# Edges of a graph attention layer: supersteps of 128 edges in place of 256

## The chip, the cores and the metric

The kernel runs on one core of a Trainium2 chip. The metric is the time of one execution on the device, in microseconds (us). TensorE (PE) multiplies matrices into PSUM; VectorE (DVE) and ScalarE (ACT) work on tiles in SBUF and PSUM; GpSimd (POOL) and SyncE (SP) here mostly issue DMA transfers. Each engine has its own instruction queue and meets the others through semaphores.

## The reference

x has 6250 nodes of 256 features. There are 100,000 edges, sorted by destination. With LN for a layer norm:

```
h     = LN(x) @ W, as [6250, 8 heads, 32]
alpha = leaky_relu(a_src[src] + a_dst[dst], 0.2)          # per edge and head
amax  = segment_max(alpha, dst)
ex    = exp(alpha - amax[dst])
out   = segment_sum(h[src] * ex / segment_sum(ex, dst)[dst], dst)
x     = x + LN(elu(out + bias + LN(x)))
x     = x + ffn(LN(x))                 # 8 experts, top 1, capacity 977
```

a_src and a_dst are products of h with the attention vectors, per head. The change concerns alpha to the segment sum, and what prepares it.

## The kernel before, in words

There are three stages that follow one another. The first normalises x, projects it and stores a table in DRAM with one row of 264 floats per node: per head 32 values and a_src. While it does so it counts the edges of each block of 128 destination nodes (49 blocks) and from that makes a schedule. The second, the edge stage, is the one that the change is about. The third finishes the nodes and runs the expert layers.

**Tiles, supersteps, batches.** A tile is 128 edges, one to a partition. A superstep is SUB tiles (2, so STEP = 256 edges) that all belong to one block of nodes; a block's last superstep is partly empty. A batch is UN supersteps (6), so NJ = SUB x UN = 12 tiles. The number of supersteps is fixed for the worst case, NSTEP = (E + NB x (STEP - 1)) // STEP with NB = 49 blocks, and NBATCH is that over UN, rounded up. The schedule, made in lines 423 to 465, says for every superstep which edge it starts at and which block it belongs to; it is written to DRAM and read back into `etab`, `btab` (block numbers, read into registers) and `bbase` (block number times 128, on every partition). Supersteps past the end point at padding edges.

**One batch** goes through these steps.
- SP loads the first edge of each superstep into registers (L539) and issues one edge load per superstep (L556).
- POOL issues one indirect DMA per tile (L570), which gathers 128 rows of the table into G. G holds four batches (PH). POOL waits until the sums of four batches ago have read the slot.
- ACT copies a_src out of G (L587), makes ten of the twelve one-hot matrices of destinations (L620, L628) and their float copies (L634), and copies a_dst of each superstep's block (L612, L613), which it finds by a register.
- DVE and PE make a running maximum over a batch's edges (scan L788, turned by PE) and then a maximum for each node and superstep (node_max L688 on PE, L835 to L826 on DVE), carried from superstep to superstep by L864 and L871.
- PE spreads a_dst and the maximum back to the edges (`spread`, L652); DVE makes alpha less its maximum (L768 to L783); ACT takes exp (L591, L592); DVE weighs the gathered rows in three parts of four tiles (`weigh`, L890).
- PE multiplies each tile's one-hot matrix with its weighted rows (`total`, L703). The two tiles of a superstep add up in PSUM, in one of two banks in turn. DVE then adds the bank to the block's rows of `acc` (`accumulate`, L918), which it finds by a register. Where a batch goes on with a block that a former one began, DVE first rescales that block (L905).

**The order** is written out by hand. `slots` takes for each engine a list of pairs (lag, step): in slot s the engine performs each step for batch s - lag, in the order of the list. So DVE's list of one slot touches four batches, and what it does for each is spread over four slots. Four slots form the body of a hardware loop (L71), and the rest before and behind it is straight code.

**The waits around an accumulate.** Before an accumulate DVE waits for the one before to be done (`d_acc`), and for the sum (`p_agg`); each wait is a queue instruction of its own. Before a sum PE waits for the weighing, and for the accumulate that last read the bank:

```
wait_for(pe, d_acc, UN * t + u - 1)                              # total, L700
wait_for(dve, d_acc, UN * t + u)                                 # accumulate, L913
dve.wait_ge(p_agg, NQ * t + (u + 1) * NQ // UN)                  # L915
a = acc[:, bass.ds(b[u] * ROW, ROW)]
dve.tensor_tensor(a, a, bAG[u % 2][:, 0:ROW], ALU.add).then_inc(d_acc, 1)
```

`total` works in NQ = 6 pieces a batch, of PW = 2 tiles, and POOL's wait for a free slot of G goes by the same pieces. `blocks` (L897) loads a batch's block numbers into DVE's registers.

Of the kernel before, what the change touches and what calls it, by code (L numbers as in the profile page):

```python
# [17 lines left out]
P = 128  # L18
F32 = mybir.dt.float32
I32 = mybir.dt.int32  # L20
BF16 = mybir.dt.bfloat16
# [4 lines left out]
HEADS, HC = 8, 32  # L26
GC = HC + 1
SUB = 2
STEP = SUB * P
UN = 6  # L30
NJ = SUB * UN
NA = 10
NQ = 6
PW = NJ // NQ
# [45 lines left out]
def build(nc, x, ed, dstp, W, att_s, att_d, bias, ln_s, ln_b, gate_w, gate_b, w1, b1, w2, b2, out):  # L80
# [10 lines left out]
    NBATCH = -(-NSTEP // UN)  # L91
    TS = 4 * P
    RW = 8
    assert NBATCH * UN <= TS and D == HEADS * HC
# [16 lines left out]
    with ExitStack() as ctx:  # L111
# [28 lines left out]
        with ExitStack() as c1:  # L140
# [28 lines left out]
            df = sb1("df", [P, NB])  # L169
            sid = sb1("sid", [P, 4], I32)  # L170
            sidf = sb1("sidf", [P, 4])
            ge = sb1("ge", [P, 4, NB])
            gd = sb1("gd", [P, 4, NB])
            bs = sb1("bs", [P, 4])
            fs = sb1("fs", [P, 4])
            es = sb1("es", [P, 4])
            esi = sb1("esi", [P, 4], I32)
            bsi = sb1("bsi", [P, 4], I32)
            bsf = sb1("bsf", [P, 4])

# [62 lines left out]
            def _(pool):  # L243
# [3 lines left out]
                          allow_small_or_imprecise_dtypes=True).then_inc(s_const, 1)  # L247
                pool.iota(sid[:, :], [[1, 4]], base=0, channel_multiplier=4).then_inc(s_const, 1)
                pool.memset(ident[:, :], 0.0).then_inc(s_const, 1)
# [76 lines left out]
            def _(dve):  # L326
# [124 lines left out]
                dve.wait_ge(link, 18)  # L451
                dve.tensor_reduce(bs[:, :], ge[:, :, :], AX_X, ALU.add).then_inc(link, 1)
                dve.tensor_tensor(gd[:, :, :], ge[:, :, :], df[:, :].unsqueeze(1).to_broadcast([P, 4, NB]),
                                  ALU.mult).then_inc(link, 1)
                dve.wait_ge(link, 20)
                dve.tensor_reduce(fs[:, :], gd[:, :, :], AX_X, ALU.add).then_inc(link, 1)
                dve.tensor_scalar(bsf[:, :], bs[:, :], float(NB - 1), None, ALU.min).then_inc(link, 1)
                dve.wait_ge(link, 22)
                dve.scalar_tensor_tensor(es[:, :], sidf[:, :], float(STEP), fs[:, :], ALU.mult, ALU.add).then_inc(link, 1)
                dve.tensor_copy(bsi[:, :], bsf[:, :]).then_inc(link, 1)  # L460
                dve.wait_ge(link, 24)
                dve.tensor_scalar(esi[:, :], es[:, :], float(E), None, ALU.min).then_inc(link, 1)
                dve.tensor_scalar(bsf[:, :], bsf[:, :], float(P), None, ALU.mult).then_inc(link, 1)
                dve.wait_ge(link, 26)
                dve.engine_nop().then_inc(s_sch, 1)
# [4 lines left out]
        with ExitStack() as c2:  # L470
# [3 lines left out]
            def sem2(name):  # L474
# [17 lines left out]
            identb = sb2("identb", [P, P], BF16)  # L492
            adr = sb2("adr", [P, NB * HEADS])
# [3 lines left out]
            cm = sb2("cm", [P, UN, HEADS])  # L497
            zb = sb2("zb", [P, UN, HEADS])
            zc = sb2("zc", [P, HEADS, H1])
            blk = sb2("blk", [P, TS])  # L500
            mk5f = sb2("mk5", [P, HEADS * H1 + 1])
# [21 lines left out]
                sem2("d_" + n) for n in "tab pre drel mk oh scan lm mk5 c mp al msg sc acc".split())  # L523
            N_C, N_AL, N_LM, N_MP = 10, 4, 5, 4
            NW = 3
# [116 lines left out]
            def _(pe):  # L642
# [48 lines left out]
                def total(q):  # L691
# [16 lines left out]
                slots(pe, NBATCH, PH, [  # L708
                    (0, turn), (1, node_max), (2, total(0)), (0, turn_max), (2, total(1)), (2, total(2)), (0, turn_oh(0)), (0, turn_oh(1)),
                    (2, total(3)), (1, spread), (2, total(4)), (2, total(5))])  # L710

            @block.vector
            def _(dve):
# [97 lines left out]
                def node_max_part(i):  # L811
                    def f(t, r, n):
                        m = mfv[:, :, 1:H1].rearrange("p h u -> p u h")
                        hi, mid, lo = (dmb[:, r % 2, k, :, HEADS:2 * HEADS] for k in range(3))
                        if i == 0:
                            dve.wait_ge(d_c, N_C * t + 8)
# [33 lines left out]
                def with_adst(t, r, n):  # L850
                    dve.wait_ge(d_c, N_C * t + 4)
                    dve.wait_ge(a_d, t + 1)
                    dve.tensor_tensor(zb[:, :, :], cm[:, :, :], adu[:, r % 2],
                                      ALU.add).then_inc(d_c, 1)

                def leaky(t, r, n):
                    dve.wait_ge(d_c, N_C * t + 5)
                    dve.scalar_tensor_tensor(zc[:, :, 1:H1].rearrange("p h u -> p u h"), zb[:, :, :], SLOPE, zb[:, :, :],
                                             ALU.mult, ALU.max).then_inc(d_c, 1)

                def running(t, r, n):
                    dve.wait_ge(d_c, N_C * t + 6)
                    dve.wait_ge(d_mk5, t + 1)
# [4 lines left out]
                def final(t, r, n):  # L868
                    dve.wait_ge(d_c, N_C * t + 7)
                    wait_for(dve, d_mp, N_MP * t)  # L870
# [4 lines left out]
                def before(t, r, n):  # L875
                    dve.wait_ge(d_c, N_C * t + 7)
                    dve.tensor_tensor(mold[:, :], mx[:, r % 2, :, 0], mk5[:, :, 1], ALU.add).then_inc(d_c, 1)

                def change(t, r, n):
                    dve.wait_ge(d_c, N_C * t + 9)  # L880
                    wait_for(dve, a_so, t - 1)
# [25 lines left out]
                def accumulate(us):  # L907
# [351 lines left out]
        with ExitStack() as c4:  # L1259
# [225 lines left out]
```

## Time and profile before

| | |
|---|---|
| time, median of 3 runs | 2060.32 us (2059.7 to 2062.3) |
| profiled execution, its own time | 2057.35 us |
| its span, first to last instruction | 2055.6 us |
| PE, DVE, ACT, POOL busy, share of the span | 68%, 65%, 47%, 57% |
| mean granted clock of TensorE | 0.82 of full speed |
| edge stage, first gather to last accumulate | 127.5 to 1309.1 us |

The span is about 2 us less than the execution's own time, since the latter also holds what lies before the first and after the last instruction. Busy shares are means over all three stages. In the rows further down the first number of a timeline row is the start in us from the span's start, and the second the duration. "L918" is line 918 of the kernel. In square brackets stands how long the engine was idle before the instruction and what ended the wait; "issue" means that no wait is seen in the profile. Instructions of one engine can overlap, so that the distance from start to start is often less than a duration.

### The profile page before, as it was taken

The page shows a single profiled execution, that of the slowest core. Times are in us where ns is not written, and L with a number is a line of the kernel's source. Part 1 is how long each engine was busy: PE and PEld are TensorE (multiplying, and loading weights), DVE is VectorE, ACT ScalarE, POOL GpSimd, SP SyncE. Part 2 cuts the span into 40 slices and gives each one's busy share as a digit, 9 for nine tenths or more (in the row PEclk, how much of TensorE's full clock was granted, in tenths as well). Part 3 has the DMA queues.
Part 4 walks back from the last instruction along what each step waited for, and adds up shares of the span by engine and source line. Part 5 has one row for each costly group of instructions (what it writes and reads, how often), then busy time and mean ns, then how long its engine had stood idle before and what let it go on. Part 6 is the DMA issues. An engine that isn't in the chain of part 4 may idle for free. (4 is left out here: it accounts for less than half of the span.)

```text
span 2055.6 us, 44300 instructions
## 1 busy us (share of the span) xinstructions
PE 1407.2 (68%) x10476; PEld 1037.1 (50%) x10476; DVE 1326.6 (65%) x4342; ACT 956.2 (47%) x2875; POOL 1165.0 (57%) x1237
## 2 busy tenths in 40 slices
PE   3735776777767777777776756302900999999997
PEld 2424555555555555555555535201900666666665
DVE  7925777777777677776777755799930344544444
ACT  2425656656666566665666635244850221112221
POOL 2047777777777777777777762478235323323222
PEclk9956788888888888888888877755555999999999
DMA  6534444444444444444444586100523222222200
GB/s 219 191 88 110 112 110 111 108 109 110 110 110 110 110 110 109 109 109 110 110 110 110 104 80 59 49 0 20 194 87 108 85 74 92 88 88 95 78 14 6
DMA packets 167065, 201.04 MB, mean 98 GB/s; under 512 B 85656, under 2 KB 128137, under 8 KB 166808
## 3 DMA queue, kind: packets, MB, share of 16 engines
q0 software_dynamic: 51488, 136.05, 26.8%
q1 hardware_dynamic: 115032, 63.14, 10.5%
q14 instruction: 112, 0.92, 0.1%
q10 hardware_dynamic: 416, 0.66, 0.1%
q8 instruction: 17, 0.28, 0.1%
HBM read 164.54 MB, written 42.38 MB: 101 GB/s over the span
## 5 line engine op out<-in xcount | busy, mean ns | idle before, releaser
L570 POOL DMA_INDIRECT G<-table,ei x888 | 846.1, 953 | 293.4 <-issue 228.1
L703 PE MATMUL bank<-G,oh 128*128 128x264 f32 x1776 | 606.0, 491 | 153.4 <-DVE G L890 149.0
L703 PEld LDWEIGHTS bank<-G,oh 128*128 128x128 f32 x1776 | 400.3, 242 | 251.4 <-issue 165.6
L918 DVE TENSOR_TENSOR acc<-acc,bank 128x264 f32 x444 | 188.8, 425 | 178.3 <-PE bank L703 144.3
L1391 ACT ACTIVATE G<-bank,b1s 128x465 f32<-128x465 f32 (+1 forms) x128 | 85.6, 669 | 425.3 <-PE bank L1364 425.3
L890 DVE TENSOR_TENSOR G<-G,bank 128x1024 f32<-128x1024 f32 x222 | 268.9, 1211 | 0.4 <-ACT bank L591 0.4
L620 ACT ACTIVATE dist<-iota_n,drel 128x128 bf16<-128x128 f32 x740 | 223.6, 387 | 0.0
L587 ACT COPY scm<-G 128x96 f32<-128x96 f32 x74 | 26.7, 361 | 334.2 <-DMA G<-table,ei 334.2
L1330 POOL DMA_INDIRECT x_sb<-xres,ti x64 | 65.8, 1028 | 192.0 <-issue 141.7
L1338 POOL DMA_INDIRECT out<-ohT,ti x64 | 67.7, 1057 | 147.8 <-DVE ohT L1454 140.0
L604 ACT COPY ohT<-bank 128x768 bf16<-128x768 bf16 x148 | 110.7, 799 | 47.4 <-PE bank L672 47.0
L661 PE MATMUL bank<-ident,scm 128*96 128x128 f32 x74 | 22.5, 304 | 154.0 <-ACT scm L587 113.1
L1411 DVE COPY oh<-bank 128x512 f32<-128x512 f32 x32 | 20.7, 686 | 161.7 <-PE bank L1354 161.6
L652 PE MATMUL bank<-dmb,ohT 128*128 128x16 bf16 x2664 | 78.3, 169 | 54.9 <-DVE dmb L826 51.2
L652 PEld LDWEIGHTS bank<-dmb,ohT 128*128 128x128 bf16 x2664 | 71.8, 96 | 84.9 <-DVE dmb L826 56.7
L1375 PE MATMUL bank<-acc,G 128*128 128x256 f32 (+1 forms) x512 | 112.6, 381 | 1.4 <-ACT G L1391 1.3
L1375 PE MATMUL bank<-w2f,G 128*128 128x256 f32 (+1 forms) x512 | 112.6, 381 | 0.6 <-ACT G L1391 0.5
L1117 PE MATMUL bank<-ident,oh 128*128 128x128 f32 x98 | 33.2, 442 | 115.1 <-DVE oh L1197 115.1
L1364 PE MATMUL bank<-oh,w1f 128*128 128x512 f32 (+1 forms) x256 | 108.3, 582 | 0.8 <-DVE oh L1411 0.8
L634 ACT CAST oh<-ohT 128x1536 f32<-128x1536 bf16 x74 | 107.7, 1456 | 0.0
L1364 PE MATMUL bank<-oh,acc 128*128 128x512 f32 (+1 forms) x256 | 106.2, 573 | 0.0
L1375 PEld LDWEIGHTS bank<-acc,G 128*128 128x128 f32 (+1 forms) x512 | 94.1, 185 | 18.9 <-issue 2.0
(230 smaller groups left out, 2682.8 us busy)
## 6 DMA issues: line engine op xcount, KB each, us to landing
G<-table,ei POOLq DMA_INDIRECT x888
xbuf<-G SPq DMA_DIRECT2D x32, 258.0 KB, 2.5
acc<-xbuf SPq DMA_DIRECT2D x16, 516.0 KB, 8.9
acc<-in_L_ffn_w SPq DMA_DIRECT2D x8, 1024.0 KB, 7.6
ei<-in_ed SPq DMA_DIRECT2D x444, 4.0 KB
table<-hrow SPq DMA_DIRECT2D x49, 132.0 KB, 1.8
xres<-x_sb SPq DMA_DIRECT2D x7, 896.0 KB
x_sb<-in_x SPq DMA_DIRECT2D x4, 1536.0 KB, 15.7
```

Of the source, the lines that this page charges most:

```text
L570: pool.indirect_dma_start(G[:, r, j * ROW:(j + 1) * ROW], None, table, bass.IndirectOffsetOnAxis(ei[:, r, j, 0:1], 0)).then_inc(s_g[r], 16)
L604: act.copy(ohTb[:, r % 2, half * NH:(half + 1) * NH, :].rearrange("p j e -> p (j e)"), bOHb[half]).then_inc(a_oh, 1)
L620: o = act.activation(dist[:, i, :], iota_n[:, :], ACT.Abs, scale=-1.0, bias=drel[:, r % 2, NJ - NA + i:NJ - NA + i + 1])
L634: act.copy(oh[:, r % 2], ohb[:, r % 2]).then_inc(a_f32, 1)
L652: mm = pe.matmul(bDE[:, j * 16:j * 16 + 16], ohTb[:, r % 2, j, :], dmb[:, r % 2, i, j // SUB, :], start=(i == 0), stop=(i == 2))
L703: mm = pe.matmul(bAG[u % 2][:, 0:ROW], oh[:, r % 2, j, :], G[:, r, j * ROW:(j + 1) * ROW], start=(s == 0), stop=(s == SUB - 1))
L890: dve.tensor_tensor(g[:, :, 0:HC], g[:, :, 0:HC], e.unsqueeze(2).to_broadcast([P, WJ * HEADS, HC]), ALU.mult).then_inc(d_msg, 1)
L918: dve.tensor_tensor(a, a, bAG[u % 2][:, 0:ROW], ALU.add).then_inc(d_acc, 1)
L1338: pool.indirect_dma_start(out, bass.IndirectOffsetOnAxis(ti[0:pm, r, m:m + 1], 0), yo[r % 2][0:pm, m, :], None, bounds_check=N - 1, oob_is ...
L1364: mm = pe.matmul(bank[2 + c % 4][:, 0:used[r % 2]], w1s[r // 2][:, k, c * P:(c + 1) * P], xT[r % 2][:, k, 0:used[r % 2]], start=(k == 0), ...
L1375: mm = pe.matmul(bank[6 + m % 2][0:pm, 0:D], h1[r % 2][:, c, m * P:m * P + pm], w2s[r // 2][:, c, :], start=(c == 0), stop=(c == FC - 1))
L1391: act.activation(h1[r % 2][:, c, 0:used[r % 2]], bank[2 + c % 4][:, 0:used[r % 2]], ACT.Relu, bias=b1s[:, bass.ds(e * FC + c, 1)]).then_in ...
```

## The change

STEP becomes 128: a superstep is one tile, a batch has twelve supersteps, still of twelve tiles. The number of batches follows from the same formula. Every tile's sum is a piece of its own (NQ = 12), leaves PSUM by an accumulate of its own, and the two banks go in turn from tile to tile. The maximum over a superstep's two tiles (`of_superstep`, L848) is gone. Tables and registers go by superstep and so have twelve entries a batch. To find room, the two schedule tables share one tensor, some tiles lie in others that are idle then, and `blk` is bfloat16. In DVE's list four accumulates (8 to 11) are done a slot later than the other eight; in the old list it was two of six.

```diff
-SUB = 2
+SUB = 1
-UN = 6
+UN = 12
-NQ = 6
+NQ = 12
-    TS = 4 * P
-    RW = 8
+    TC = 7
+    TS = TC * P
+    RW = 16
-        etab = sb("etab", [1, NBATCH * RW], I32)
-        btab = sb("btab", [1, NBATCH * RW], I32)
+        tabs = sb("tabs", [33, NBATCH * RW], I32)
+        etab, btab = tabs[0:1, :], tabs[32:33, :]
...
-                for q in range(4):
+                for q in range(TC):
                     dve.tensor_scalar(ge[:, q, :], csi[:, :], sidf[:, q:q + 1], None, ALU.is_le).then_inc(link, 1)
...
-            blk = sb2("blk", [P, TS])
+            blk = sb2("blk", [P, TS], BF16)
...
                 slots(pe, NBATCH, PH, [
-                    (0, turn), (1, node_max), (2, total(0)), (0, turn_max), (2, total(1)), (2, total(2)), (0, turn_oh(0)), (0, turn_oh(1)),
-                    (2, total(3)), (1, spread), (2, total(4)), (2, total(5))])
+                    (0, turn), (1, node_max), (2, total(0)), (2, total(1)), (0, turn_max), (2, total(2)), (2, total(3)), (2, total(4)),
+                    (2, total(5)), (0, turn_oh(0)), (0, turn_oh(1)), (2, total(6)), (2, total(7)), (1, spread), (2, total(8)),
+                    (2, total(9)), (2, total(10)), (2, total(11))])
...
-                def of_superstep(t, r, n):
-                    dve.wait_ge(d_c, N_C * t + 3)
-                    dve.tensor_reduce(cm[:, :, :], cand[:, :, :].rearrange("p (u s) h -> p u h s", s=SUB), AX_X, ALU.max).then_inc(d_c, 1)
...
                 slots(dve, NBATCH, PH, [
-                    (0, edge_marks), (3, accumulate([4])), (0, scan_marks), (2, with_dst), (2, alpha), (0, one_hot(0)),
-                    (2, less_max), (3, accumulate([5])), (2, bounded), (2, blocks), (0, one_hot(1)),
-                    (1, presence), (2, weigh(0)), (2, rescale), (0, scan), (1, candidates), (1, of_superstep),
-                    (1, with_adst), (2, weigh(1)), (0, last_marks), (1, leaky), (2, accumulate([0])), (1, running), (0, last_max),
-                    (2, accumulate([1])), (1, final), (0, last_max_part(0)), (1, before), (1, node_max_part(0)), (2, weigh(2)),
-                    (0, last_max_part(1)), (1, change), (1, node_max_part(1)), (2, accumulate([2])), (0, last_max_part(2)),
-                    (1, node_max_part(2)), (0, last_max_part(3)), (1, node_max_part(3)), (2, accumulate([3]))])
+                    (0, edge_marks), (3, accumulate([8])), (0, scan_marks), (2, with_dst), (3, accumulate([9])), (2, alpha),
+                    (0, one_hot(0)), (2, less_max), (3, accumulate([10])), (2, bounded), (3, accumulate([11])), (2, blocks), (0, one_hot(1)),
+                    (1, presence), (2, weigh(0)), (2, rescale), (0, scan), (1, candidates),
+                    (1, with_adst), (2, weigh(1)), (2, accumulate([0])), (0, last_marks), (1, leaky), (2, accumulate([1])), (1, running),
+                    (0, last_max), (2, accumulate([2])), (1, final), (0, last_max_part(0)), (1, before), (2, weigh(2)), (2, accumulate([3])),
+                    (1, node_max_part(0)), (0, last_max_part(1)), (1, change), (2, accumulate([4])), (1, node_max_part(1)), (2, accumulate([5])),
+                    (0, last_max_part(2)), (1, node_max_part(2)), (2, accumulate([6])), (0, last_max_part(3)), (1, node_max_part(3)),
+                    (2, accumulate([7]))])
...
-            b2s = c4.enter_context(nc.sbuf_tensor("b2s", [P, NX * D], F32))
+            b2s = xf[:, 6 * MT * D:6 * MT * D + NX * D]
```

In this list edge_marks is L735 and L738, scan_marks L746, with_dst L768, alpha L773, one_hot L759, less_max L777, bounded L783, presence L835 to L839, candidates L843, with_adst L853, last_marks L751, leaky L858, running L864, last_max L793, final L871, before L877, change L882, last_max_part L801 to L807, and node_max_part L818 to L826.

## Rows read from the trace of the kernel before

**Rows 1.** The page: busy us, share of the span and instructions of each engine.
```profile
PE 1407.2 (68%) x10476; PEld 1037.1 (50%) x10476; DVE 1326.6 (65%) x4342; ACT 956.2 (47%) x2875; POOL 1165.0 (57%) x1237
```

**Rows 2.** Timeline of GpSimd, first gather to the first wait (start, duration, idle before).
```profile
127.47 1.04 POOL L570 DMA_INDIRECT G<-table,ei  x1 [11.46 <-DMA ei<-in_ed]
...
1212.92 0.95 POOL L570 DMA_INDIRECT G<-table,ei  x1 [0.30 <-issue]
1219.56 0.95 POOL L570 DMA_INDIRECT G<-table,ei  x1 [5.69 <-PE bank L703]
```

**Rows 3.** Waits, 400 to 1000 us: total us, times, longest.
```profile
ACT scm L587 <- DMA G<-table,ei: 157.5, 40, 5.2
...
DVE nl L735 <- issue: 29.1, 10, 3.4
```

**Rows 4.** Timeline of VectorE, one loop end and one slot.
```profile
746.45 0.18 DVE L735 TENSOR_TENSOR nl<-ei 128x24 f32<-128x24 int32 x1 [3.27 <-issue]
...
747.26 0.43 DVE L918 TENSOR_TENSOR acc<-acc,bank 128x264 f32 x1 [0.41 <-issue]
...
759.61 0.20 DVE L826 TENSOR_TENSOR dmb<-mxr,dmb 128x48 bf16<-128x48 f32 x1
...
760.39 0.17 DVE L735 TENSOR_TENSOR nl<-ei 128x24 f32<-128x24 int32 x1
...
762.23 0.43 DVE L918 TENSOR_TENSOR acc<-acc,bank 128x264 f32 x1 [1.58 <-PE bank L703]
...
763.78 0.43 DVE L918 TENSOR_TENSOR acc<-acc,bank 128x264 f32 x1
...
765.08 0.16 DVE L835 TENSOR_SCALAR t<-bank 128x12 f32<-128x12 f32 x1
...
768.94 0.46 DVE L751 TENSOR_SCALAR lmb<-nl,is_last_p 128x12 bf16<-128x12 f32 x1
...
769.19 0.42 DVE L918 TENSOR_TENSOR acc<-acc,bank 128x264 f32 x1
...
770.09 0.43 DVE L918 TENSOR_TENSOR acc<-acc,bank 128x264 f32 x1
...
770.91 1.21 DVE L890 TENSOR_TENSOR G<-G,bank 128x1024 f32<-128x1024 f32 x1
...
773.37 0.20 DVE L826 TENSOR_TENSOR dmb<-mxr,dmb 128x48 bf16<-128x48 f32 x1
773.80 0.43 DVE L918 TENSOR_TENSOR acc<-acc,bank 128x264 f32 x1 [0.23 <-issue]
```

**Rows 5.** Timeline of TensorE, same slot; two records to a tile.
```profile
760.86 2.03 PE L703 MATMUL bank<-G,oh 128*128 128x264 f32 x8
...
766.67 1.15 PE L703 MATMUL bank<-G,oh 128*128 128x264 f32 x4 [2.25 <-DVE G L890]
```

**Rows 6.** Groups by line and shape, 400 to 1000 us: busy us, mean ns, idle.
```profile
L788 DVE TENSOR_TENSOR_SCAN fm<-mT,bank 96x128 f32<-96x128 f32 x40 | 16.3, 408 | 0.0
...
L871 DVE TENSOR_TENSOR_SCAN mf<-mk,mx 128x56 f32<-128x56 f32 x40 | 10.7, 268 | 0.0
...
L848 DVE TENSOR_REDUCE cm<-cand 128x48 f32<-128x96 f32 x40 | 10.2, 254 | 1.4
```

**Rows 7.** Queue instructions of L539 and L556: ns min/median/max.
```profile
L539 DVEq TENSOR_LOAD <-btab x66: 803/812/833, 203.4 to 1187.1; - x66
...
L556 SPq DMA_DIRECT2D ei<-in_ed x444: 332/333/2479, 122.2 to 1199.0; - x148
```

**Rows 8.** Timeline of VectorE, the loop's first slot and the stage's end.
```profile
199.62 0.18 DVE L735 TENSOR_TENSOR nl<-ei 128x24 f32<-128x24 int32 x1
...
1282.35 0.43 DVE L918 TENSOR_TENSOR acc<-acc,bank 128x264 f32 x1
...
1308.65 0.43 DVE L918 TENSOR_TENSOR acc<-acc,bank 128x264 f32 x1 [0.46 <-PE bank L703]
```

**Rows 9.** Busy us of L703 in a stretch: PE, PEld, granted clock, DMA share, GB/s.
```profile
767.70:771.40 3.70, 3.65 (x9) 2.13 (x8) 0.54 0.38 107
```

More of the change, by code:

```diff
@@ L169, in build @@
             df = sb1("df", [P, NB])
[L170 to L179, printed above, removed]
+            sid = sb1("sid", [P, TC], I32)
+            sidf = sb1("sidf", [P, TC])
+            ge, gd = (ohT[:, :, :, :].rearrange("p a b c -> p (a b c)")[:, 1024 + i * 512:1024 + i * 512 + TC * NB]
+                      .rearrange("p (q n) -> p q n", q=TC) for i in range(2))
+            bs = sb1("bs", [P, TC])
+            fs = sb1("fs", [P, TC])
+            es = sb1("es", [P, TC])
+            esi = sb1("esi", [P, TC], I32)
+            bsi = sb1("bsi", [P, TC], I32)
+            bsf = sb1("bsf", [P, TC])
             XCH = 4
@@ L247, in _ @@
                           allow_small_or_imprecise_dtypes=True).then_inc(s_const, 1)
-                pool.iota(sid[:, :], [[1, 4]], base=0, channel_multiplier=4).then_inc(s_const, 1)
+                pool.iota(sid[:, :], [[1, TC]], base=0, channel_multiplier=TC).then_inc(s_const, 1)
                 pool.memset(ident[:, :], 0.0).then_inc(s_const, 1)
@@ L448, in _ @@
                 dve.tensor_tensor(df[:, 0:NB - 1], fb[:, 1:NB], fb[:, 0:NB - 1], ALU.subtract).then_inc(link, 1)
-                for q in range(4):
+                for q in range(TC):
                     dve.tensor_scalar(ge[:, q, :], csi[:, :], sidf[:, q:q + 1], None, ALU.is_le).then_inc(link, 1)
-                dve.wait_ge(link, 18)
+                dve.wait_ge(link, 21)
                 dve.tensor_reduce(bs[:, :], ge[:, :, :], AX_X, ALU.add).then_inc(link, 1)
-                dve.tensor_tensor(gd[:, :, :], ge[:, :, :], df[:, :].unsqueeze(1).to_broadcast([P, 4, NB]),
+                dve.tensor_tensor(gd[:, :, :], ge[:, :, :], df[:, :].unsqueeze(1).to_broadcast([P, TC, NB]),
                                   ALU.mult).then_inc(link, 1)
-                dve.wait_ge(link, 20)
+                dve.wait_ge(link, 23)
                 dve.tensor_reduce(fs[:, :], gd[:, :, :], AX_X, ALU.add).then_inc(link, 1)
                 dve.tensor_scalar(bsf[:, :], bs[:, :], float(NB - 1), None, ALU.min).then_inc(link, 1)
-                dve.wait_ge(link, 22)
+                dve.wait_ge(link, 25)
                 dve.scalar_tensor_tensor(es[:, :], sidf[:, :], float(STEP), fs[:, :], ALU.mult, ALU.add).then_inc(link, 1)
                 dve.tensor_copy(bsi[:, :], bsf[:, :]).then_inc(link, 1)
-                dve.wait_ge(link, 24)
+                dve.wait_ge(link, 27)
                 dve.tensor_scalar(esi[:, :], es[:, :], float(E), None, ALU.min).then_inc(link, 1)
                 dve.tensor_scalar(bsf[:, :], bsf[:, :], float(P), None, ALU.mult).then_inc(link, 1)
-                dve.wait_ge(link, 26)
+                dve.wait_ge(link, 29)
                 dve.engine_nop().then_inc(s_sch, 1)
@@ L492, in build @@
             identb = sb2("identb", [P, P], BF16)
-            adr = sb2("adr", [P, NB * HEADS])
+            adr = oh[:, :, :, :].rearrange("p a b c -> p (a b c)")[:, 0:NB * HEADS]
             adb = sb2("adb", [P, 3, NB * HEADS], BF16)
@@ L496, in build @@
             cand = sb2("cand", [P, NJ, HEADS])
-            cm = sb2("cm", [P, UN, HEADS])
             zb = sb2("zb", [P, UN, HEADS])
             zc = sb2("zc", [P, HEADS, H1])
-            blk = sb2("blk", [P, TS])
+            blk = sb2("blk", [P, TS], BF16)
             mk5f = sb2("mk5", [P, HEADS * H1 + 1])
@@ L523, in build @@
                 sem2("d_" + n) for n in "tab pre drel mk oh scan lm mk5 c mp al msg sc acc".split())
-            N_C, N_AL, N_LM, N_MP = 10, 4, 5, 4
+            N_C, N_AL, N_LM, N_MP = 9, 4, 5, 4
             NW = 3
@@ L815, in f @@
                         if i == 0:
-                            dve.wait_ge(d_c, N_C * t + 8)
+                            dve.wait_ge(d_c, N_C * t + 7)
                             wait_for(dve, p_de, t - 1)
@@ L844, in candidates, with with_adst @@
                                       ALU.add).then_inc(d_c, 1)
-                def of_superstep(t, r, n):
+                def with_adst(t, r, n):
                     dve.wait_ge(d_c, N_C * t + 3)
-                    dve.tensor_reduce(cm[:, :, :], cand[:, :, :].rearrange("p (u s) h -> p u h s", s=SUB), AX_X, ALU.max).then_inc(d_c, 1)
-                def with_adst(t, r, n):
-                    dve.wait_ge(d_c, N_C * t + 4)
                     dve.wait_ge(a_d, t + 1)
-                    dve.tensor_tensor(zb[:, :, :], cm[:, :, :], adu[:, r % 2],
+                    dve.tensor_tensor(zb[:, :, :], cand[:, :, :], adu[:, r % 2],
                                       ALU.add).then_inc(d_c, 1)
                 def leaky(t, r, n):
-                    dve.wait_ge(d_c, N_C * t + 5)
+                    dve.wait_ge(d_c, N_C * t + 4)
                     dve.scalar_tensor_tensor(zc[:, :, 1:H1].rearrange("p h u -> p u h"), zb[:, :, :], SLOPE, zb[:, :, :],
@@ L861, in running @@
                 def running(t, r, n):
-                    dve.wait_ge(d_c, N_C * t + 6)
+                    dve.wait_ge(d_c, N_C * t + 5)
                     dve.wait_ge(d_mk5, t + 1)
@@ L868, in final @@
                 def final(t, r, n):
-                    dve.wait_ge(d_c, N_C * t + 7)
+                    dve.wait_ge(d_c, N_C * t + 6)
                     wait_for(dve, d_mp, N_MP * t)
@@ L875, in before @@
                 def before(t, r, n):
-                    dve.wait_ge(d_c, N_C * t + 7)
+                    dve.wait_ge(d_c, N_C * t + 6)
                     dve.tensor_tensor(mold[:, :], mx[:, r % 2, :, 0], mk5[:, :, 1], ALU.add).then_inc(d_c, 1)
                 def change(t, r, n):
-                    dve.wait_ge(d_c, N_C * t + 9)
+                    dve.wait_ge(d_c, N_C * t + 8)
                     wait_for(dve, a_so, t - 1)
```

## The prediction

> **What bounds the kernel now.** I read the page first. Busy shares of 57 to 68% [rows 1] name no engine: they are means over three stages. The change touches the second, the edge stage, from the first gather at 127 us to the last accumulate at 1309 us, so every later view is of that stretch.
>
> The timeline of GpSimd comes next. The gathers start at 127.47 and the last undisturbed one is at 1212.92 [rows 2]: 72 batches of twelve, 863 intervals, so 1085.45 / 863 = 1.258 us each and 15.09 us a batch. A gather is 0.95 us of work and 0.30 us until the next can issue, and the gap is 0.30 whether the page puts it down to issue or to a wait on TensorE: GpSimd never really waits until 1213. The waits view agrees from the other side: ScalarE's copy of the logits waits for a gather in all 40 batches, 157.5 us together [rows 3]. So the stage is paced by the gather issue, 15.09 us a batch.
>
> What is next? VectorE, and it is close. In the timeline of one slot (one pass of VectorE's list, which touches four batches) the last node-max piece L826 stands at 759.61 and again at 773.37 [rows 4]: 13.76 us for a slot with little gather wait in it. Every fourth slot VectorE also sits 3.27 us idle before L735 at the loop's end (10 times, 29.1 us, in the waits view) [rows 3, 4]. Part of that comes back, because TensorE runs ahead meanwhile: the first accumulate then follows L735 after 0.81 us (747.26 - 746.45) instead of 1.84 (762.23 - 760.39). So the branch costs 3.27 - 1.03 = 2.24 us, 0.56 a slot. VectorE's own pace is 13.76 + 0.56 = 14.3 us against 15.09 for the gathers. It has 0.8 us to spare, no more.
>
> **The change part by part.**
>
> *Batches.* STEP 256 gives (100000 + 49 x 255) // 256 = 439 supersteps, 74 batches; STEP 128 gives 829, 70 batches. Gathers go from 888 to 840. While gathers pace the stage, 48 x 1.258 = 60 us go.
>
> *Six more accumulates a batch.* This is the term that decides. An accumulate is 425 ns or so, and its neighbour starts 0.35 us later; but two accumulates cannot follow each other at that pitch. Each waits on VectorE's own queue for the one before to be finished, then for its PSUM sum, then forms its address. Where both sums were ready, with two short instructions between, the pitch is 770.09 - 769.19 = 0.90 us [rows 4]. Twelve at 0.90 are 10.8 us of serial chain. Work between two of them is free only up to 0.55 us, and where the new list has less, VectorE stalls. So I walk the new list through one slot.
>
> First part, L826 to L835. Before: 765.08 - 759.61 = 5.47. The first accumulate here waits for spread and then two tiles, at 762.23, so +2.62 after L826. TensorE does four tiles in 2.03 us at full clock [rows 5], 0.51 each; one tile fewer puts the new accumulate 8 at +2.11. Accumulate 9 comes 0.90 later, +3.01. Accumulate 10 has alpha, a one-hot and less_max ahead of it: the five instructions between the old pair took 763.78 - 762.23 = 1.55, plus 0.35 for accumulate 9 and 0.1 that 9 waits, so +4.1. Accumulate 11 has one instruction ahead, so the full pitch: +5.0. From there to L835, as before, 765.08 - 763.78 = 1.30: +6.3. **0.85 us more.**
>
> Second part, L835 to the next L826. Before: 773.37 - 765.08 = 8.29. The first accumulate stood at 769.19 - 765.08 = 4.11; L848 is gone (0.26) [rows 6] and L751 and L858 now follow it (769.19 - 768.94 = 0.25): +3.6. Accumulate 1 at +4.5, 2 at +5.4, each one pitch on. From there to the third weighing 770.91 - 770.09 = 0.82, the weighing 1.2: accumulate 3 at +7.4. (Wider operands: a scan is 268 ns on 56 elements and 408 on 128 [rows 6], so 0.09 more on 104. The node-max piece of 0.1 that moves out pays for it.) Accumulates 4, 5, 6 have one to three pieces of 0.1 to 0.2 us between them, less than 0.55: one pitch each, +8.3, +9.2, +10.1. Two pieces later L826, +10.6. Accumulate 7 follows L826 by 0.43 as the old one did (773.80 - 773.37). **2.3 us more.** TensorE stays just ahead in this walk: a sum needs its bank freed by the accumulate two before (1.8 us at 0.90 a pitch), and a tile plus both hand-overs is less than that at full clock.
>
> A slot is then 6.3 + 10.6 = 16.9 us. The branch: accumulate 8 would follow L735 by 1.84 - 0.51 = 1.33, so the idle 3.27 gives back only 0.52 and costs 2.75, 0.69 a slot. 17.6 us.
>
> *Register loads.* VectorE and ScalarE load twelve registers, not six. VectorE's load of six is 812 ns [rows 7], just ahead of the second one-hot, on the path. Between 0 (one fixed trip) and 0.8 us (price by register); the row is one size and can't separate them. I take the middle, 0.4. Slot: **18.0 us.** From below: six adds at their 0.35 us, nothing stalled, L848 gone, 0.3 for wider operands and 0.5 of the old wait for two tiles given back: 13.76 + 2.1 - 0.26 + 0.3 - 0.5 = 15.4, with the branch 16.1.
>
> The Trainium skill ("Runtime: NRT & Kernel Launch", Instruction fetch mechanics) prices a register load from HBM at about 200 ns per register. The trace's six in 812 ns, out of SBUF, are below that, 135 ns each if proportional. By the page's price six more would be 1.2 us and the slot 18.8, an estimate the sum doesn't use.
>
> *Hidden parts.* ScalarE's twelve more small copies: even if all its 956 us [rows 1] lay in the edge stage, that is 12.9 a batch, and 18 leaves 5 us for them; if late they hold up spread. SyncE issues twelve loads a batch instead of six at 333 ns [rows 7], 2 us more of a queue that waits most of the time. GpSimd waits twelve times, not six; these waits show no gap today [rows 2], and with VectorE slower GpSimd has time in hand. TensorE's work per tile is the same. The tables alias others; no cost inside the loop.
>
> *Before the loop.* Six more issues before the first gather (2 us), three more compares, wider reductions and a longer table to broadcast: between 2 and 7 us, I take 4.5, nearest to the issues' own row.
>
> *Sum.* The loop starts with slot 4, L735 at 199.62 [rows 8]. After: 4.5 later for the start and 2 for accumulates in slots 2 and 3. Loop: 64 slots (4 to 67) x 18.0 = 1152. Slots 68 and 69 are outside it, no branch: 2 x 17.3 = 34.6. Then three partial slots: before, from the add at 1282.35 (next slot 0.35 later, 1282.7) to the end of 1308.65 + 0.43 = 1309.1: 26.4; by the walk 5.5 more, 31.9. End: 199.6 + 6.5 + 1152 + 34.6 + 31.9 = 1424.6 against 1309.1: **+115.5**. The later stages see nothing of it. The profiled execution took 2057.35 (span 2055.6), 3 us under the median of 2060.32, inside the runs' spread. 2057.35 + 115.5 = **2173 us**.
>
> **Rivals.**
>
> *A. The gathers still pace.* Then 60 us go, 4.5 and 5.5 come back: 2057 - 60 + 10 = 2007. For it: rows 2 today. Against: VectorE would have to take six more accumulates into 0.8 us of slack plus its 1.58 us wait for two tiles, and 0.35 alone times six is 2.1. Chance 0.07.
>
> *B. Faster or even: VectorE paces, but accumulates cost only their engine time.* Place: the chain from accumulate to accumulate. If the queue's part of the 0.90 pitch overlaps better in the denser list, the slot is 16.1: 66 slots x 1.9 less than the forecast is 125, so 2048. It decides at a slot near 16.2, where the time is 2054; below that the four batches saved weigh more. For it: VectorE's long weighings let its queue run ahead. Against: 0.90 was measured in such a place. Chance 0.16.
>
> *C. Slower still: TensorE's clock.* In 767.70 to 771.40 the matmuls of the sums ran at a granted 0.54, mostly its lower level 1.2 GHz, after 2.25 us idle [rows 5, 9]; at that rate one tile is 0.9. If these half-rate stretches reach accumulates 4 to 7, two hand-overs and a tile pass 1.8 us, 0.8 a slot, and the register load at its full 0.8 adds 0.4: 19.2, 66 x 1.2 = 79 more, 2252. The Trainium skill ("TensorE: Matmul & The Clock Gate", A second HAM failure mode: psum-queue depth-cycling) says that small idles between matmul groups that cycle through PSUM banks make the clock swing. The new order has twelve such groups for six. Chance 0.2.
>
> That the batches do not become 70 can't be: the count is arithmetic on constants.
>
> **How the numbers follow.** Forecast 0.55, A 0.07, B 0.16, C 0.2; 0.02 for what I haven't seen. About 0.2% (4 us) is what a measurement of this kernel can tell from no change. Faster takes A and half of B: 0.15; same a small slice of B: 0.02; slower 0.83. The forecast's own range: the pitch is good to 0.05, about eight of them count, 0.4 a slot; the load is good to 0.4; together some 0.7, 46 us, so 2127 to 2219. For 8 in 10 it reaches into B and C: 2055 to 2245.
>
> **What would show it.** Right: the gathers no longer at even 1.25 us but waiting for TensorE's sums in most batches; L918 to L918 near 0.9 us in the stretch of accumulates 3 to 7; L735 to L735 near 17.3 within the loop. The register load's row shows its price. Wrong: an even row of gathers (A), pitches well under 0.9 (B), or L918 waiting long for L703 with granted clock near 0.5 (C).

## The result, and the profile after

The changed kernel took **2176.89 us** (median; 2173.62 to 2181.74) against 2061.12 us for the kernel before on the same chip: ratio 1.0564, 95% interval 1.0538 to 1.059. That is 5.6% slower, 4 us above the 2173 forecast. Four batches and 48 gathers fewer bought nothing; the edge stage became longer by about the predicted amount.

The page of the changed kernel: span, busy times, the slices of the granted clock, and the groups of the gather and the accumulate, which is now L915.

```profile
span 2180.0 us, 49087 instructions
...
PE 1494.1 (69%) x10032; PEld 999.7 (46%) x10032; DVE 1467.6 (67%) x4531; ACT 1003.1 (46%) x3591; POOL 1129.1 (52%) x1189
...
PEclk9867786777776788877777677665555699999999
...
L570 POOL DMA_INDIRECT G<-table,ei x840 | 809.3, 963 | 444.3 <-PE bank L703 265.4
...
L915 DVE TENSOR_TENSOR acc<-acc,bank 128x264 f32 x840 | 359.2, 428 | 212.3 <-PE bank L703 129.7
```

The busy shares differ by one to five points from [rows 1] and don't show what happened. The waits between 400 and 1000 us do (engine, line, what it waited for: us in total, times, longest): one line of the kernel before, then four of the changed kernel.

```profile
POOL G L570 <- PE bank L703: 24.4, 80, 0.3
```

```profile
POOL G L570 <- PE bank L703: 133.2, 173, 3.9
...
DVE acc L915 <- PE bank L703: 52.0, 90, 1.6
DVE acc L915 <- issue: 32.4, 124, 0.6
...
DVE nl L736 <- issue: 24.8, 9, 2.9
```

In the kernel before none of these waits is longer than the 0.3 us that always lie between two gathers [rows 2]. Now they reach 3.9 us: before 46 of the 404 gathers in this stretch the gap is over 0.35 us and ends with a sum, 94 us together. ScalarE's wait for a gather, the first line of [rows 3], has gone. The gathers no longer pace the stage. That VectorE's list does, with the accumulates in it, is what e1 and e3 below show. Here is VectorE's timeline from accumulate 3 of a slot on (start, duration, idle before it and what ended the wait); the lines answer to the accumulates of [rows 4].

```profile
792.14 0.16 DVE L836 TENSOR_SCALAR t<-bank 128x12 f32<-128x12 f32 x1
...
799.67 0.41 DVE L915 TENSOR_TENSOR acc<-acc,bank 128x264 f32 x1
...
800.52 0.43 DVE L915 TENSOR_TENSOR acc<-acc,bank 128x264 f32 x1
...
801.38 0.43 DVE L915 TENSOR_TENSOR acc<-acc,bank 128x264 f32 x1 [0.20 <-issue]
...
802.26 0.43 DVE L915 TENSOR_TENSOR acc<-acc,bank 128x264 f32 x1 [0.21 <-PE bank L703]
...
802.78 0.25 DVE L827 TENSOR_TENSOR dmb<-mxr,dmb 128x96 bf16<-128x96 f32 x1
803.11 0.43 DVE L915 TENSOR_TENSOR acc<-acc,bank 128x264 f32 x1
```

Accumulates 3 to 7 start 0.85, 0.86, 0.88 and 0.85 us apart, although each has only 0.43 us of work. (The one at 802.26, accumulate 6, waits a little for its sum.) This slot's second part (L836 to L827, before L835 to L826) is 802.78 - 792.14 = 10.64 us.

One thing in the trace was not in the forecast's sum. In 16 of the 70 slots the second part took about 12.3 us. Such a slot (its L836 is at 664.58) on TensorE, and then the same lines of the slot above:

```profile
666.19 2.12 PE L703 MATMUL bank<-G,oh 128*128 128x264 f32 x4 [2.54 <-DVE G L887]
...
672.62 1.25 PE L703 MATMUL bank<-G,oh 128*128 128x264 f32 x2 [0.69 <-DVE acc L915]
673.66 1.49 PE L672 MATMUL bank<-identb,ohT 128*128 128x128 bf16 x12
674.94 2.08 PE L703 MATMUL bank<-G,oh 128*128 128x264 f32 x4
```

```profile
800.14 0.71 PE L703 MATMUL bank<-G,oh 128*128 128x264 f32 x2 [1.24 <-DVE acc L915]
800.69 0.83 PE L672 MATMUL bank<-identb,ohT 128*128 128x128 bf16 x12
801.36 1.22 PE L703 MATMUL bank<-G,oh 128*128 128x264 f32 x4
```

The windows of both slots (stretch: length, busy PE, then granted clock, DMA share, GB/s):

```profile
668.00:671.00 3.00, 2.77 (x7) 0.50 0.16 45
671.00:673.00 2.00, 1.31 (x3) 0.50 0.45 120
673.00:676.00 3.00, 3.00 (x17) 0.50 0.35 100
```

```profile
792.20:796.00 3.80, 2.25 (x5) 0.50 0.33 66
796.00:799.00 3.00, 2.38 (x7) 0.79 0.27 66
799.00:801.00 2.00, 0.86 (x8) 1.00 0.34 108
```

Both slots have a spell at 1.2 GHz (granted 0.50). In the usual slot it has ended before L672, the turn of the one-hots (twelve transposes between the sums of tiles 5 and 6). In the 12.3 us slot it covers the turn, which then takes 1.49 us for 0.83 with the sums around it stretched too. Accumulate 6 waits for sum 6, which stands behind the turn. In the 12.3 us slot:

```profile
676.38 0.43 DVE L915 TENSOR_TENSOR acc<-acc,bank 128x264 f32 x1 [1.60 <-PE bank L703]
```

The two go together everywhere: in each of the 16 slots the turn took 1.48 or 1.49 us, and in every other slot, but for those in which the stage fills, 0.83.

### The profile page after: what moved, and what is told of

Its sections match the earlier page's. It is cut to its first block and busy times, and to the rows that moved or that the text cites. A ratio compares the mean times of both kernels' runs of the same rounds, so it can differ in the third digit from the quotient of the medians.

```text
span 2180.0 us, 49087 instructions
## 1 busy us (share of the span) xinstructions
PE 1494.1 (69%) x10032; PEld 999.7 (46%) x10032; DVE 1467.6 (67%) x4531; ACT 1003.1 (46%) x3591; POOL 1129.1 (52%) x1189
## 5 line engine op out<-in xcount | busy, mean ns | idle before, releaser
L570 POOL DMA_INDIRECT G<-table,ei x840 | 809.3, 963 | 444.3 <-PE bank L703 265.4
L703 PE MATMUL bank<-G,oh 128*128 128x264 f32 x1680 | 701.4, 546 | 314.3 <-DVE G L887 168.5
L703 PEld LDWEIGHTS bank<-G,oh 128*128 128x128 f32 x1680 | 353.6, 249 | 564.6 <-DVE acc L915 335.2
L915 DVE TENSOR_TENSOR acc<-acc,bank 128x264 f32 x840 | 359.2, 428 | 212.3 <-PE bank L703 129.7
L887 DVE TENSOR_TENSOR G<-G,bank 128x1024 f32<-128x1024 f32 x210 | 254.5, 1212 | 0.5 <-issue 0.5
L620 ACT ACTIVATE dist<-iota_n,drel 128x128 bf16<-128x128 f32 x700 | 211.4, 387 | 0.0
L591 ACT ACTIVATE bank<-a 128x96 f32<-128x96 f32 x70 | 17.8, 254 | 337.2 <-DVE a L784 280.9
L613 ACT COPY dmb<-adb 128x24 bf16 x840 | 172.8, 206 | 0.0
L612 ACT COPY adu<-adst 128x8 f32 x840 | 161.6, 192 | 0.1
L1373 PEld LDWEIGHTS bank<-w2f,G 128*128 128x128 f32 (+1 forms) x512 | 94.1, 185 | 17.5 <-issue 2.0
```

The costliest lines, as they stand in the source:

```text
L570: pool.indirect_dma_start(G[:, r, j * ROW:(j + 1) * ROW], None, table, bass.IndirectOffsetOnAxis(ei[:, r, j, 0:1], 0)).then_inc(s_g[r], 16)
L612: act.copy(adu[:, r % 2, u, :], adst[:, bass.ds(b[u] * HEADS, HEADS)])
L613: o = act.copy(dmb[:, r % 2, :, u, 0:HEADS], adb[:, :, bass.ds(b[u] * HEADS, HEADS)])
L620: o = act.activation(dist[:, i, :], iota_n[:, :], ACT.Abs, scale=-1.0, bias=drel[:, r % 2, NJ - NA + i:NJ - NA + i + 1])
L703: mm = pe.matmul(bAG[u % 2][:, 0:ROW], oh[:, r % 2, j, :], G[:, r, j * ROW:(j + 1) * ROW], start=(s == 0), stop=(s == SUB - 1))
L887: dve.tensor_tensor(g[:, :, 0:HC], g[:, :, 0:HC], e.unsqueeze(2).to_broadcast([P, WJ * HEADS, HC]), ALU.mult).then_inc(d_msg, 1)
```

## The experiments

**e1, half the adds.** Accumulates of even tiles are left out, so half of the sum is missing. TensorE's matmuls, the gathers and the other DMAs stay; TensorE's wait for an accumulate goes with the accumulate, so only the sums of odd tiles wait for one.

```diff
 for u in us:
+    if u % 2 == 0:
+        continue
```

> The changed kernel without the accumulates of the even tiles, so half of the sum is left out; everything else (twelve one-tile sums, twelve registers, twelve edge loads, 70 batches) stays. Theory (the chain from accumulate to accumulate on VectorE's queue sets the slot): six links of 0.86 us go, of which some 3 us a slot were not hidden; VectorE's slot falls to about 14.4 us, under the gathers' 15.06, and the gathers pace again: 840 x 1.258 us, about 2005 us, 1995 to 2025. Rival (the cost is in what comes with supersteps of one tile: wider node-max operands, longer register loads, more small copies and edge loads): the time stays above 2120.

Measured 2003.71 us, ratio 0.9732 (0.9712 to 0.9751), as the chain's theory said. GpSimd of this kernel:

```profile
699.61 0.95 POOL L570 DMA_INDIRECT G<-table,ei  x1 [0.30 <-issue]
700.87 0.94 POOL L570 DMA_INDIRECT G<-table,ei  x1 [0.30 <-issue]
```

The even row of [rows 2] is back, with 840 gathers instead of 888. So the six added accumulates, with the waits that hang on them, are what holds up the gathers; the rest of the change doesn't do it by itself.

**e3a and e3b, is it the add's work or its waits?** In the kernel before, each add is cut into two of 132 columns. In e3a both halves carry both waits, in e3b only the first does.

```diff
+for i in range(2):   # e3a: the two waits stand inside, e3b: ahead of the loop
+    a = acc[:, bass.ds(b[u] * ROW + i * (ROW // 2), ROW // 2)]
+    dve.tensor_tensor(a, a, bAG[u % 2][:, i * (ROW // 2):(i + 1) * (ROW // 2)], ALU.add).then_inc(d_acc, 1)
```

> The kernel before, with every accumulate cut into two of 132 columns, each with both waits of its own: twelve accumulates a batch with nothing else of the change (six registers, sums of two tiles, 74 batches). Theory (the chain): a half of some 0.29 us plus 0.43 of queue is a pitch of 0.72; less the 0.14 by which the first half is shorter, 0.58 x 6 = 3.5 us a slot on VectorE's 14.3, so 17.8 against 15.09: 70 slots x 2.7, +190, about 2250, 2200 to 2300. Rival (an accumulate costs its engine time only): 0.2 us each, 15.5 a slot, +30, about 2090, as in the run without the waits.

> The same cut into two halves, but the second half follows the first without waits of its own (other columns, same sum): twelve adds on the engine, six links in the chain. Theory (the chain): only the engine's 0.2 us for each further half and its address, 1.2 us a slot on 14.3, so 15.5 against 15.09: +30, about 2090, 2061 to 2115. Rival (the number of adds counts, not the waits between them): the same as with the waits, above 2180.

e3a took 2227.88 us (1.0821, 1.0799 to 1.0842), e3b 2062.14 (1.0018, 1.0005 to 1.003). Timeline of VectorE, two halves in e3a and two in e3b (there one row, x2):

```profile
759.22 0.28 DVE L919 TENSOR_TENSOR acc<-acc,bank 128x132 f32 x1
759.86 0.29 DVE L919 TENSOR_TENSOR acc<-acc,bank 128x132 f32 x1 [0.36 <-DVE acc L919]
```

```profile
759.96 0.49 DVE L919 TENSOR_TENSOR acc<-acc,bank 128x132 f32 x2
```

The same bytes and as many adds; 166 us between them. In e3a the second half starts 0.64 us after the first, 0.36 of it idle; in e3b two halves end within 0.49. The price of a further accumulate is that it waits for the one before it, with the queue instructions that carry the waits, and not its columns. (e3b's 2062 alone says less: its gathers still follow each other every 1.25 us, so it shows only that VectorE's 0.8 us to spare were enough. The two rows above show the price.)

**e2, one wait carrier less.** Each accumulate issues two short queue instructions (`own`), each to carry one wait. The first is dropped, so its wait stays with the next.

```diff
 wait_for(dve, d_acc, UN * t + u)
-own(dve, gate_dve)
 dve.wait_ge(p_agg, NQ * t + (u + 1) * NQ // UN)
```

> The changed kernel, with one queue instruction fewer before each accumulate: the wait for the accumulate before and the wait for the sum share one carrier. Theory (the queue's steps between one accumulate's end and the next one's start are part of the chain): the pitch falls from 0.86 to about 0.77 us; some eight of twelve pitches in a slot lie at the floor, so 0.7 us a slot over 66 slots, 46 us: about 2130, 2110 to 2150. Rival (the pitch is made by TensorE's sums and bank hand-overs, or by the engine's own work): within 10 us of 2177.

A miss: 2174.65 us (1.0568, 1.055 to 1.0585), no gain that can be told from noise. Accumulates 6 and 7 of a long slot:

```profile
801.80 0.43 DVE L914 TENSOR_TENSOR acc<-acc,bank 128x264 f32 x1 [1.60 <-PE bank L703]
802.55 0.43 DVE L914 TENSOR_TENSOR acc<-acc,bank 128x264 f32 x1
```

The pitch did fall, 0.86 to 0.76 us, and the first part's median from 6.29 to 5.98. But the second part's went only from 10.80 to 10.71, and it exceeded 11.5 us in 31 slots instead of 16. So the accumulates were not the only chain there. The one that runs through TensorE (accumulate 3, sum 5, the turn, sum 6, accumulate 6) took over, and the next runs take that apart. Part of the loss is the clock: in all 31 long slots the turn took 1.48 or 1.49 us.

**e9, the turn earlier**, and **e10, the same with e2's edit.**

```diff
-(2, total(5)), (0, turn_oh(0)), (0, turn_oh(1)), (2, total(6)),
+(0, turn_oh(0)), (0, turn_oh(1)), (2, total(5)), (2, total(6)),
```

> The changed kernel with TensorE's twelve one-hot transposes one place earlier, ahead of the sum of tile 5 instead of behind it; TensorE waits 1.25 us for an accumulate there. Theory (a second chain, accumulate 3, sum 5, transposes, sum 6, accumulate 6, 2.6 us at full clock and 4.2 at half, sets the slot where the clock is at half): the 16 of 70 slots whose second part takes 12.3 us lose some 1.4 us each, the others stay at three pitches of 0.86: -22, about 2155, 2140 to 2168. Rival (the pitch of the accumulates alone sets the slot): within 6 us of 2177.

> The same place of the transposes, and one carrier for both waits of an accumulate, as in the run that gained nothing. Theory (both chains were level, so the shorter pitch only moved the wait to TensorE): now three pitches of 0.76 count, 0.3 less in 39 slots, and the 31 slots at half clock lose some 1.4: -12 and -43 from 2175, about 2120, 2105 to 2140. Rival (the pitch never mattered): as the run with the transposes alone, or 2175.

e9 took 2167.44 us (1.0509, 1.0488 to 1.0531): clear of the changed kernel's interval and just inside the expectation, though the gain is 9 us and not 22. No slot is above 11.5 us any more, though the turn is still at half rate in many: it now runs while TensorE would otherwise wait for accumulate 3. e10 took 2119.46 (1.0276, 1.0258 to 1.0293), as expected. The carrier that gave nothing in e2 gives 48 us here. That is two chains in parallel: shortening one alone bought 2 or 9 us, both together 57.

**e11, the twelve register loads later** (`blocks`, the load that VectorE does for its twelve accumulate addresses, behind the first weighing; the second one-hot ahead of accumulate 11), on e10.

```diff
-(3, accumulate([10])), (2, bounded), (3, accumulate([11])), (2, blocks), (0, one_hot(1)),
-(1, presence), (2, weigh(0)), (2, rescale),
+(3, accumulate([10])), (2, bounded), (0, one_hot(1)), (3, accumulate([11])),
+(1, presence), (2, weigh(0)), (2, blocks), (2, rescale),
```

> As the run before it, and the load of twelve registers moved behind the first weighing, with the one-hot between accumulates 10 and 11. Theory (the load's 0.85 us lies on VectorE's path to the node maximum): the first part of a slot falls from 5.9 to about 5.5 us, where TensorE's node_max then holds it: -30, about 2090, 2070 to 2110. Rival (node_max holds it already): no change from the run before it.

A miss: 2144.57 us (1.0404, 1.0386 to 1.0423), slower than e10. The first part fell as expected, 5.99 to 5.29, but the second rose from 10.38 to 11.71. TensorE's timeline in such a slot:

```profile
814.64 1.49 PE L672 MATMUL bank<-identb,ohT 128*128 128x128 bf16 x12
815.92 2.64 PE L703 MATMUL bank<-G,oh 128*128 128x264 f32 x6
```

Of 70 turns 64 took above 1 us, and 52 of them 1.48 or 1.49. Either the clock does this, or the moved one-hot sends TensorE's work late.

**e12 and e13, matmuls into the idle stretch.** TensorE gets fourteen matmuls that nobody reads, behind the node-max transposes: on e11 (e12), and on the changed kernel alone (e13).

```diff
+def warm(t, r, n):
+    wait_for(pe, d_acc, UN * t - 1)
+    for _ in range(14):
+        pe.matmul(bAG[0][:, 0:P], identb[:, :], identb[:, :], start=True, stop=True)
-(1, node_max), (2, total(0)),
+(1, node_max), (2, warm), (2, total(0)),
```

> The kernel of e11 with fourteen extra 128x128 matmuls on TensorE, whose products nobody reads, in the gap between the node-max transposes and the sum of tile 0, held until accumulate 10 so that they fill the end of that gap. Theory (e11 lost its gain to TensorE's clock: idle before the sum of tile 0, at half rate through the turn of the one-hots and the sums of tiles 5 to 7, which stand on the chain of accumulates): the second part of the slot falls from 11.6 to about 10.3 us, 66 slots x 1.2 = about 80 us less, so about 2065 us (2055 to 2095), and the turn of the one-hots reads about 0.8 us where it read 1.49. Rival (the clock is not it; the moved one-hot itself sends TensorE's work late, and more matmuls can only cost): 2144 us or more.

> The changed kernel with the same fourteen extra matmuls and nothing else. Theory (the 16 slots of 70 whose second part took 12.3 us in place of 10.8 are those in which TensorE came to the sum of tile 0 at half rate and stayed there): those slots go, 16 x 1.5 = 24 us, so about 2153 us (2140 to 2168). Rival (not the clock): 2177 us or more.

Both missed, e13 by its sign: 2114.8 us (1.0259, 1.0241 to 1.0276), 30 us less than e11 where 80 were expected, and 2226.15 (1.0801, 1.0783 to 1.0819). The accumulate that they waited for was long done, so they ran at once and left idle behind them: 1.66 us in the usual slot of e13. Windows of one slot of e13:

```profile
849.90:854.00 4.10, 3.34 (x56) 1.00 0.51 103
854.00:855.00 1.00, 0.00 (x0) 0.86 0.61 139
855.00:860.00 5.00, 4.62 (x10) 0.50 0.22 56
860.00:864.70 4.70, 4.01 (x18) 0.50 0.42 115
```

The clock falls in the idle as before, but the spell lasts to 864.7 and takes in the turn (862.62). Slots above 11.5 us: 49 of 70. Of the 15 slots in which that idle was only about 0.5 us, 13 are not among them. The edit had moved the spell, not removed it.

**e14 and e15, the idle filled.** The same on e11 and on the changed kernel, but with fourteen matmuls at once and fourteen when VectorE's presence (L836 of the changed kernel) is done; e14 has twelve more ahead of the sum of tile 2.

```diff
+def busy(m, late=False):
+    def f(t, r, n):
+        if late:
+            pe.wait_ge(d_c, N_C * t + 1)
+        pe.wait_ge(a_oh, 2 * t + 1)
+        for _ in range(m):
+            pe.matmul(bOH[0][:, 0:P], identb[:, :], identb[:, :], start=True, stop=True)
+    return f
-(1, node_max), (2, total(0)), (2, total(1)), (0, turn_max), (2, total(2)),
+(1, node_max), (1, busy(14)), (1, busy(14, True)), (2, total(0)), (2, total(1)), (0, turn_max),
+(1, busy(12)), (2, total(2)),     # busy(12) in e14 only
```

> The kernel of e11 with forty extra 128x128 matmuls a slot on TensorE, whose products nobody reads and which fill the two idle stretches around the sum of tile 0: fourteen at once behind the node-max transposes, fourteen when VectorE's presence is done, twelve ahead of the sum of tile 2. At either rate they end before the sum they stand in front of is due. (The extra matmuls of e12 and e13 ran at once and left 0.9 and 1.66 us of idle behind them; this is the same question with the idle gone.) Theory (one spell at half rate in each slot, begun by the idle around the sum of tile 0, costs where it reaches the turn of the one-hots): no such spell outside the slots with the branch, the turn reads 0.83 us, the second part of the slot falls from 11.6 us to about 10.4, 66 slots x 1.2 = 80 us less than e11: about 2065 us (2050 to 2090). Rival (the moved one-hot itself sends TensorE's work late and its clock follows from that): 2110 us or more.

> The changed kernel with the twenty-eight extra matmuls of e14 around VectorE's presence and nothing else. Theory (16 of 70 slots take 12.3 us in place of 10.8 because the half-rate spell reaches the turn of the one-hots): the spell no longer begins in the slots without the branch, most of the 16 go, 10 to 16 x 1.5 = 15 to 24 us less, about 2156 us (2140 to 2168). Rival (filling one idle only moves the start of the spell to a later one, as e13 did, and then it falls on the turn more often): 2185 us or more.

e14 took 2080.82 us (1.0102, 1.0085 to 1.0119): 64 us less than e11 for forty extra matmuls a slot. Its TensorE timeline, and the windows of that slot:

```profile
771.81 1.72 PE L714 MATMUL bank<-identb 128*128 128x128 bf16 x28
773.74 1.15 PE L703 MATMUL bank<-G,oh 128*128 128x264 f32 x4 [0.20 <-DVE G L897]
...
778.82 0.83 PE L672 MATMUL bank<-identb,ohT 128*128 128x128 bf16 x12
```

```profile
773.70:776.00 2.30, 2.10 (x17) 1.00 0.51 122
776.00:780.00 4.00, 2.81 (x18) 1.00 0.28 77
```

No slot is above 11.5 us (46 in e11), the second part's median is 10.48, and 69 of 70 turns took 0.83. TensorE was given more to do, the order is e11's, and the loss is more than gone, 39 us under e10: the clock's theory stands and its rival falls. (The first part is 0.04 longer than e11's.)

e15 took 2169.73 (1.0535, 1.0515 to 1.0555), 7 us less than the changed kernel, with intervals that overlap, and just outside the 2168 I allowed. The slots without a spell on the turn got shorter (10.55 for 10.80), but those with one became 21. Windows of such a slot:

```profile
784.00:789.00 5.00, 4.83 (x57) 0.50 0.53 114
790.00:795.00 5.00, 3.14 (x11) 1.00 0.21 56
795.00:796.00 1.00, 0.07 (x1) 0.95 0.49 127
796.00:799.00 3.00, 3.00 (x16) 0.50 0.35 93
```

The spell that began at the loop's end is over by 790, and a new one begins in the idle of 1.22 us that ends at 795.93, where TensorE waits for accumulate 3, right ahead of the turn at 796.97. Seven of the 21 slots are like this one. In the other 14 the spell begins 2.5 to 4.6 us ahead of the turn, in or behind the idle of about 1.27 us ahead of the sum of tile 2, which e14 fills in part and e15 doesn't. So the rival was half right: with one stretch of idle filled, the clock falls in a later one. Why it does so in these slots and not in the other 48, most of which have the same two stretches of idle, is not shown.

**e5, the padding spread.** A run on the kernel before. Its padding edges all gather row 0 of the table; here they gather rows 0, 1, 2 and so on.

```diff
-np.concatenate([src, np.zeros(2 * STEP, np.int32)])
+np.concatenate([src, np.arange(2 * STEP, dtype=np.int32)])
```

> The kernel before, with the padding edges' sources going over 512 different rows instead of all pointing to row 0. Theory (at the end of the edge stage before, the gathers of 58 empty tiles all read one row and land slowly, so that the last batch lands at 1271 and not at about 1246): 20 to 25 us less, about 2036, 2030 to 2045. Rival (VectorE, with 14.3 us a batch, holds the end as well): less than 10 us.

It took 2035.69 us (0.9871, 0.9855 to 0.9888), 27 us less than the kernel before, measured beside it at 2062.25. Windows of the kernel before, and then of e5 (DMA share is the number before the GB/s; all five engines' busy times stand ahead of the clock):

```profile
700.00:770.00 70.00, 52.71 (x532) 39.59 (x530) 51.87 (x191) 43.55 (x140) 52.93 (x57) 0.84 0.43 110
1190.00:1260.00 70.00, 37.92 (x377) 29.67 (x378) 37.13 (x133) 34.13 (x109) 40.93 (x43) 0.73 0.85 81
```

```profile
1190.00:1260.00 70.00, 52.13 (x513) 39.55 (x514) 52.53 (x195) 46.07 (x151) 42.04 (x45) 0.85 0.32 88
```

With one row gathered again and again, the DMA engines are busy twice as long for fewer bytes; in e5 the same stretch has a share of 0.32. That is what ended the even row of gathers at 1213 in [rows 2]: in e5 they go on, about every 1.25 us, to the last. The last accumulate came 23 us earlier.

## Why the prediction was right

**The gathers stop pacing.** Right: the waits of the changed kernel and e1 show it. Rival A (2007) is what e1 reached with half the adds gone (2004).

**Six accumulates cost their pitch, not their work.** This was the deciding term. Forecast 0.90 us, measured 0.85 to 0.88, and e3a against e3b shows that the waits make it. Rival B, an overlap that hides the queue's part, did not happen.

**The two parts of a slot.** First part 6.3 forecast and 0.4 for the register load, which stands in it: 6.7; measured 6.29 (median), load included. Second part 10.6 and 10.80. The usual slot takes 17.13 us, where 16.9 and the register load's 0.4 made 17.3.

**The register load** was mis-sized. VectorE's queue instructions of L539 (ns: min, median, max):

```profile
L539 DVEq TENSOR_LOAD <-tabs x61: 846/849/870, 213.4 to 1293.1; - x61
```

Six more registers cost 849 - 812 = 37 ns [rows 7], not 400: a fixed trip. Of the two ends in the text the lower was right. The Trainium skill ("Runtime: NRT & Kernel Launch", Instruction fetch mechanics) has about 200 ns per register for loads from HBM; these come from SBUF, and the measured 6 ns for each further register decides here.

**The branch.** Four slots in a row inside the loop take about 19.8, 16.6, 17.1 and 17.1 us: (19.8 - 17.13 + 16.6 - 17.13) / 4 = 0.54 a slot, forecast 0.69.

**TensorE's clock** was left out of the sum and put down as rival C, at all slots or none. It struck 14 of the 64 loop slots (and the two behind the loop), at about 1.5 us each: 0.33 a slot. 17.13 + 0.54 + 0.33 = 18.00; the mean of the 64 loop slots, (1361.8 - 208.5) / 64, is 18.02, against 18.0 forecast. That the slot fits so well is luck in part: the first part with its load came 0.4 us under and the branch 0.15 under, the second part 0.2 over and the clock 0.33 over, and the four cancel. Taken one by one they make some 10 to 26 us each over the loop.

**The ends.** The loop's slot 4 began at 208.5 (206.1 forecast) and the last accumulate ended at 1432.8 (1424.6): 2.4 us late at the start, 1.3 in the loop, 4.5 behind it, of which the two long slots there are some 3. The stage became 123.7 us longer, forecast 115.5. The span grew by 2180.0 - 2055.6 = 124.4, so the later stages saw nothing of it, as written. The profiled execution, 2181.74, is the longest of four; the medians lie 115.8 apart.

**What the forecast did not see** is the second chain, from accumulate 3 through TensorE to accumulate 6, nearly as long as the first. The walk set a tile and two hand-overs against two pitches; it left out the turn, 0.83 us, which stands between the sums of tiles 5 and 6. In the slot at 792.14 accumulate 6 follows accumulate 3 by 802.26 - 799.67 = 2.59 us through TensorE, and three pitches of 0.86 are 2.58. "TensorE stays just ahead in this walk" holds, so far as it does, at full clock only. There it cost the forecast almost nothing; at half clock it is the 1.5 us of the long slots, and e2 and e11 missed on it. The Trainium skill ("TensorE: Matmul & The Clock Gate", A second HAM failure mode: psum-queue depth-cycling) says that short idles between matmul groups that rotate through PSUM banks make the clock swing between its levels. The runs agree: granted 0.771 on average in e11, 0.893 in e14, the same order with most of that idle filled.

What stays open: why the spell reached the turn in just 16 slots (in six of them it had begun at the loop's end, some 14.5 us ahead of the turn), when the idle before the sum of tile 0 was 2.54 us, or about 2.1 behind a loop's end, in slots of either kind; and why it did in 31 slots of e2 and 21 of e15.

## What to carry to other kernels

Halving a superstep doubles the hand-overs, and in a chain of read-modify-writes on one engine the hand-over (here 0.43 us of an 0.86 us pitch) is the price; measure it between two such instructions in the trace whose inputs were ready, and walk the new order with it. Before cutting one chain, look for the one beside it: e2's edit was worth nothing clear with the second chain in place and 48 us with that chain out of the way. And see what padding reads: spread over rows it cost 27 us less.

## What was unexpected of the hardware

- More matmuls made the kernel faster by 64 us (e14 against e11), and in another place slower by 49 (e13 against the changed kernel): what counts is whether the spell at 1.2 GHz falls on matmuls that somebody waits for.
- A register load's time is its trip: 812 ns for six registers, 849 for twelve.
- Gathers of one and the same row hold the DMA engines 85% busy at 81 GB/s, where gathers of many rows took 43% at 110.
